# Which engine copies turned probabilities out of PSUM in a two-layer graph attention kernel

## What was changed

In each chunk ScalarE now copies items 2 and 3 whole, both halves of `ps_turn` in one instruction of 1024 columns, once the second half has been turned. For items 4 to 7 the copies stay as they were. VectorE copies nothing for items 2 and 3. TensorE, before it turns a half, waits for the copy that last read it: `moved_a` for a first half always, and for a second half `moved_a` if the item before was copied whole, else `moved_b`, which now counts four items in a chunk. The rest of the diff gives names to constants and index expressions with unchanged values, and moves VectorE's wait for the ring of `probs_turned` to every item that it copies. The diff, cut to its core:

```diff
+WHOLE = (2, 3)
+HALVED_ITEMS = TURN_ITEMS - len(WHOLE)
+HALVED_OF_FRAME = CHUNKS * HALVED_ITEMS
+def is_whole(n):
+    return n % CHUNK in WHOLE
+def halved_of(n):
+    return HALVED_ITEMS * (n // CHUNK) + sum(1 for col in range(BLOCK_ITEMS, n % CHUNK) if col not in WHOLE)
...
             def turn_probs(fr, n, off):
                 m = TURNS_OF_FRAME * off + turn_of(n)
                 pe.wait_ge(probs_ready, fr.count(ITEMS, ITEMS * off + n + 1))
-                for half, (moved, turned) in enumerate(((moved_a, turned_a), (moved_b, turned_b))):
-
-                    wait(pe, moved, fr.count(TURNS_OF_FRAME, m))
+                prev, back = before(n, 1 if n % CHUNK > BLOCK_ITEMS else BLOCK_ITEMS + 1)
+                for half, turned in enumerate((turned_a, turned_b)):
+
+                    if half == 0 or is_whole(prev):
+                        wait(pe, moved_a, fr.count(TURNS_OF_FRAME, m))
+                    else:
+                        wait(pe, moved_b, fr.count(HALVED_OF_FRAME, HALVED_OF_FRAME * (off + back) + halved_of(prev) + 1))
...
                     pe.wait_ge(moved_a, fr.count(TURNS_OF_FRAME, TURNS_OF_FRAME * off + TURN_ITEMS * (c + 1)))
-                    pe.wait_ge(moved_b, fr.count(TURNS_OF_FRAME, TURNS_OF_FRAME * off + TURN_ITEMS * (c + 1)))
+                    pe.wait_ge(moved_b, fr.count(HALVED_OF_FRAME, HALVED_OF_FRAME * off + HALVED_ITEMS * (c + 1)))
...
             def move_turned(fr, n, off):     # ScalarE
-                act.wait_ge(turned_a, fr.count(TURNS_OF_FRAME, TURNS_OF_FRAME * off + turn_of(n) + 1))
+                m = TURNS_OF_FRAME * off + turn_of(n)
+                halves = 2 if is_whole(n) else 1
+                act.wait_ge((turned_a, turned_b)[halves - 1], fr.count(TURNS_OF_FRAME, m + 1))
                 if turn_of(n) % 2 == 0:
 
-                    wait(act, pv_ready, fr.count(CHUNKS, CHUNKS * off + (turn_of(n) - PT_RING) // TURN_ITEMS + 1))
-                nc.scalar.activation(probs_turned[:, turn_of(n) % PT_RING, 0:TILES // 2, :],
-                                     ps_turn[:, 0, :].rearrange("p (k q) -> p k q", q=P), ACT.Copy)\
+                    wait(act, pv_ready, fr.count(CHUNKS, (m - PT_RING) // TURN_ITEMS + 1))
+                nc.scalar.activation(probs_turned[:, turn_of(n) % PT_RING, 0:halves * TILES // 2, :],
+                                     ps_turn[:, 0:halves, :].rearrange("p b (k q) -> p (b k) q", q=P), ACT.Copy)\
                     .then_inc(moved_a, 1)
...
             def frame(fr):                   # VectorE, once in each slot
-                    item, off = before(n, 2)
-                    if fr.has(off) and (fr.cur or off == -1):
-                        if is_block(item):
-                            turn_blocks(fr, item, off)
-                        else:
-                            move_turned(fr, item, off)
+                    item, off = before(n, TURN_LAG)
+                    if not (is_block(item) or is_whole(item)) and fr.has(off) and (fr.cur or off == -1):
+                        move_turned(fr, item, off)
+                    item, off = before(n, BLOCK_LAG)
+                    if is_block(item) and fr.has(off) and (fr.cur or off == -1):
+                        turn_blocks(fr, item, off)
```

More of the change, by code:

```diff
@@ L22 @@
 RING = 3
+TURN_LAG = 2
+BLOCK_LAG = 2
 EPS = 1e-5
@@ L38 @@
 BLOCKS_OF_FRAME = CHUNKS * BLOCK_ITEMS
+WHOLE = (2, 3)
+HALVED_ITEMS = TURN_ITEMS - len(WHOLE)
+HALVED_OF_FRAME = CHUNKS * HALVED_ITEMS
 QUADRANTS = P // HEAD
 QUADRANT_KEYS = TOKENS // QUADRANTS
-SLOT_SHUFFLE = BLOCK_ITEMS + 2
+SLOT_SHUFFLE = BLOCK_ITEMS + BLOCK_LAG
 SHUFFLE_TARGETS = {0: (0,), 1: (1,), 2: (2,), 3: (3,)}
@@ L196, in turn_of, with part_buf @@
     return TURN_ITEMS * (n // CHUNK) + n % CHUNK - BLOCK_ITEMS
+def is_whole(n):
+    return n % CHUNK in WHOLE
+def halved_of(n):
+    return HALVED_ITEMS * (n // CHUNK) + sum(1 for col in range(BLOCK_ITEMS, n % CHUNK) if col not in WHOLE)
+def part_buf(index):
+    return index % 4 // 2
 def before(n, lag):
@@ L314, in stack_dmas @@
             g, j = divmod(index, 4)
-            buf = j // 2
+            buf = part_buf(index)
             wait(eng, lo_ready, fr.projection(index, off))
@@ L335, in split_lo @@
         def split_lo(eng, fr, index, off):
-            buf = index % 4 // 2
+            buf = part_buf(index)
             eng.wait_ge(hi_ready, fr.projection(index, off))
@@ L411, in frame @@
                             elif g == 1:
-                                sp_wait(fr, shared_filled, fr.turn("P", 3, 1))
+                                sp_wait(fr, shared_filled, fr.turn("P", 3, off))
                             elif fr.cur:
@@ L636, in move_projected @@
                 scale = 1.0 if j < 2 else consts[:, (fr.odd + off) % 2, 1:2]
-                nc.scalar.activation(part_lo[:, j // 2, :], ps_shared[:], ACT.Identity, scale=scale)\
+                nc.scalar.activation(part_lo[:, part_buf(index), :], ps_shared[:], ACT.Identity, scale=scale)\
                     .then_inc(shared_drained, 1)
             def split_hi(fr, index, off):
-                buf = index % 4 // 2
+                buf = part_buf(index)
                 act.wait_ge(shared_drained, fr.turn("P", index, off))
@@ L744, in move_turned @@
             def move_turned(fr, n, off):
-                dve.wait_ge(turned_b, fr.count(TURNS_OF_FRAME, TURNS_OF_FRAME * off + turn_of(n) + 1))
-                if turn_of(n) % 2 == 0:
-                    wait(dve, pv_ready, fr.count(CHUNKS, CHUNKS * off + (turn_of(n) - PT_RING) // TURN_ITEMS + 1))
+                m = TURNS_OF_FRAME * off + turn_of(n)
+                dve.wait_ge(turned_b, fr.count(TURNS_OF_FRAME, m + 1))
+                wait(dve, pv_ready, fr.count(CHUNKS, (m - PT_RING) // TURN_ITEMS + 1))
                 nc.vector.tensor_copy(probs_turned[:, turn_of(n) % PT_RING, TILES // 2:TILES, :],
```

## The program it belongs to

```python
q = (x @ Wq.T).reshape(B, N, 12, 32)
k = (x @ Wk.T).reshape(B, N, 12, 32)
v = (x @ Wv.T + bv).reshape(B, N, 12, 32)
a = jnp.einsum('bnhd,bmhd->bhnm', q, k) * 384 ** -0.5 + encoding_bias[:, None]
pad_mask = jnp.all(a == 0, axis=-1)
a = jnp.where(pad_mask[..., None], -jnp.inf, a)
a = jnp.nan_to_num(jax.nn.softmax(a, axis=-1))
o = jnp.einsum('bhnm,bmhd->bnhd', a, v).reshape(B, N, 384)
x = _layernorm(x + o @ Wo.T + bo)
```

## Baseline

| | |
|---|---|
| median of 3 runs | 3994.44 us (3993.01 to 3998.42) |
| the profiled execution: time, span | 3995.96 us, 3994.3 us |
| PE (TensorE matmul) busy | 3797.9 us, 95% of the span |
| DVE (VectorE) busy | 3444.9 us, 86% |
| ACT (ScalarE) busy | 2772.5 us, 69% |
| POOL (GpSimd) busy | 2375.5 us, 59% |
| granted TensorE clock, mean | 0.992 of full speed |
| chain that ended last | PE 57%, DVE 13%, issue 13%, POOL 9%, DMA 5%, ACT 2% |

### Profiler output for the unedited kernel

One profiled execution on the slowest core, in us unless ns is written; L12 is line 12 of the kernel. 1 busy time (PEld: TensorE's weight loads), 2 busy tenths in 40 slices (PEclk: granted clock), 3 DMA queues, 4 the chain that ended last, 5 costly groups with the idle time before them and its releaser, 6 DMA issues.

```text
span 3994.3 us, 91833 instructions
## 1 busy us (share of the span) xinstructions
PE 3797.9 (95%) x28032; PEld 2384.3 (60%) x28032; DVE 3444.9 (86%) x5636; ACT 2772.5 (69%) x4929; POOL 2375.5 (59%) x4945
## 2 busy tenths in 40 slices
PE   6999999999999999999999999999999999999997
PEld 3666666666566665666656666666655666666654
DVE  3898888989898898988988889888888988988896
ACT  3776767767676675767767677676776867767674
POOL 2565656656566665656656666555665656656565
PEclk8999999999999999999999999999999999999999
DMA  5565656646466464655646556465564656646552
GB/s 148 140 171 123 166 142 167 180 114 175 130 160 172 125 175 124 163 160 140 173 120 165 158 138 178 117 169 151 152 168 115 171 141 165 176 120 171 138 136 72
DMA packets 366752, 596.11 MB, mean 149 GB/s; under 512 B 110352, under 2 KB 196496, under 8 KB 366224
## 3 DMA queue, kind: packets, MB, share of 16 engines
q1 hardware_dynamic: 259216, 362.07, 34.0%
q0 software_dynamic: 107008, 227.75, 22.8%
HBM read 161.56 MB, written 25.17 MB: 47 GB/s over the span
## 4 chain that ended last, share of the span: by engine, by line
PE 57%; DVE 13%; issue 13%; POOL 9%; DMA 5%; ACT 2%; DVEq 1%; SPq 1%; POOLq 0%; ACTq 0%
PE ps_turn L561 17%; PE ps_scores L548 10%; PE ps_out L588 9%; PE ps_shared L491 8%; PE ps_shared L511 6%; DVE probs_blocks L758 6%; POOL blocks_moved L357 6%; DMA blocks_moved<-probs_blocks 4%; PE ps_shared L523 4%; DVE probs L726 3%; DVE probs_turned L749 2%; PE ps_out L532 1%; ACT probs L666 1%; DVE neg_max L726 1%; SPq L333 1%
## 5 line engine op out<-in xcount | busy, mean ns | idle before, releaser
L666 ACT ACTIVATE probs<-probs,neg_max 128x1024 f32<-128x1024 f32 x1536 | 1764.2, 1149 | 692.9 <-DVE neg_max L726 683.7
L726 DVE CUSTOM_DVE_ANT_0 probs<-ps_scores,adj_sb,factors 128x1024 f32<-128x1024 f32 x1536 | 1966.1, 1280 | 170.5 <-PE ps_scores L548 81.5
L357 POOL DMA_DIRECT2D blocks_moved<-probs_blocks x3072 | 1534.2, 507 | 360.1 <-DVE probs_blocks L758 329.9
L561 PEld LDWEIGHTS ps_turn<-ident,probs 128*128 128x128 f32 x9216 | 1034.2, 141 | 514.8 <-issue 300.3
L561 PE MATMUL ps_turn<-ident,probs 128*128 128x128 f32 x9216 | 1263.0, 277 | 72.7 <-DVE probs_turned L749 62.4
L548 PE MATMUL ps_scores<-k_stack,q_stack 128*128 128x512 f32 x3072 | 1236.7, 484 | 30.4 <-issue 12.1
L675 ACT ACTIVATE probs_turned<-ps_turn 128x512 f32<-128x512 f32 x1152 | 679.9, 590 | 370.3 <-PE ps_turn L561 362.1
L749 DVE COPY probs_turned<-ps_turn 128x512 f32<-128x512 f32 x1152 | 788.4, 684 | 151.9 <-PE ps_turn L561 138.5
L588 PE MATMUL ps_out<-blocks_moved,values 128*32 128x256 f32 x3072 | 808.8, 386 | 41.4 <-DMA blocks_moved<-probs_blocks 40.7
L588 PE MATMUL ps_out<-probs_turned,values 128*32 128x256 f32 x9216 | 820.6, 387 | 0.0
L548 PEld LDWEIGHTS ps_scores<-k_stack,q_stack 128*128 128x128 f32 x3072 | 507.3, 191 | 280.3 <-issue 164.6
(11 more groups left out here) (43 smaller groups left out, 2062.5 us busy)
## 6 DMA issues: line engine op xcount, KB each, us to landing
blocks_moved<-probs_blocks POOLq DMA_DIRECT2D x3072, 64.0 KB, 2.6
adj_sb<-in_adj SPq DMA_DIRECT2D x64, 1024.0 KB, 5.5
k_stack<-part_hi SPq DMA_DIRECT2D x768, 64.0 KB, 3.3
k_stack<-part_lo SPq DMA_DIRECT2D x768, 64.0 KB, 3.2
q_stack<-part_hi SPq DMA_DIRECT2D x760, 64.0 KB, 2.3
q_stack<-part_lo SPq DMA_DIRECT2D x760, 64.0 KB, 2.0
out<-res POOLq DMA_DIRECT2D x126, 192.0 KB, 2.9
x_in<-out SPq DMA_DIRECT2D x66, 192.0 KB, 5.0
```

The lines of the kernel that those rows point to most:

```text
L357: eng.dma_start(blocks_moved[HEAD * b:HEAD * (b + 1), c % 2, a, :, :], probs_blocks[HEAD * a:HEAD * (a + 1), b, :, :])\
L561: last = nc.tensor.transpose(ps_turn[:, half, P * k:P * (k + 1)], probs[:, n % RING, HALF * half + P * k:HALF * half + P * (k + 1)], ident[:])
L666: nc.scalar.activation(probs[:, n % RING, :], probs[:, n % RING, :], ACT.Exp, bias=neg_max[:, c % 2, col:col + 1], scale=-1.0, accum_out=r ...
L726: nc.vector.tensor_tensor_reduce(out=probs[:, n % RING, :], in0=ps_scores[:, n % 2, :], in1=adj_sb[:, qt, :], scale=consts[:, fr.odd, 0:1] ...
```

## On the chip

The kernel now needs 0.93% less time.

The changed kernel took 3959.64 us (median of 4 runs, 3952.39 to 3963.57), the kernel before 3995.03 us (4 runs): a ratio of 0.9907, 95% interval 0.9895 to 0.992, or 35 us less.

The account below looks back on a forecast made before the run. TensorE, busy for 95% of the span, was taken to bound the kernel. Some 42 us won from waits for VectorE's copies, about 12 us lost to new waits and 5 us added for earlier passes gave 35 us less: 3960 us, range 3915 to 4008.

Parts of the forecast that it names:

- main mechanism: Slots 4 and 5: VectorE, late from its block turns, copies item 2 late, and TensorE stands 0.38 us before item 3's second half.
- The wait for VectorE's copies: TensorE's largest wait, 62.4 us in all, arising in slots 4 and 5; two thirds, some 42 us, taken as won.
- ScalarE's extra work: 384 copies of 1024 instead of 512 columns add some 0.55 us each, about 210 us, bringing ScalarE from 69% to 75%.
- New waits for ScalarE's longer copies: TensorE newly waits for ScalarE's longer copies, as the first half of item 3 starts later; about 12 us lost.
- VectorE's earlier passes over the scores: VectorE, relieved of copies, starts its score passes earlier; 5 us added to the gain.
- Item 3 counted as a gain like item 2: Items 2 and 3: their 384 VectorE copies are counted together in one gain of 42 us, with no separate term for item 3.
- The ceiling: TensorE, busy 95% of the span: only what it waits can be won, about 196 us or 1.0 us a chunk.
- The opposite outcome: Joint 1.1 us copies end the overlap; 0.15 us more wait for items 3 and 4 per chunk gives 4052 us; slower 0.18.

## Looking back

### Why the prediction was right, and which of its terms were not

The prediction said 3960 us; measured were 3959.64 us. Its main mechanism was right. That its sum was right to the microsecond was luck: misses in both directions cancelled. It left out a cost of 22 us, took that of the longer copies at half its size and the gain of VectorE's earlier passes at less than half, and it counted only idle time, of which 8 us went, while busy time fell by 31 us.

The main cause of the 35 us: in each chunk item 2's second half sat in PSUM until VectorE, late from its block turns, had also passed over the scores of item 4, and TensorE stood before item 3. ScalarE, free earlier, now takes that half. With item 2 alone handed over, the kernel took 3938.16 us, 56 us less than before, and TensorE's wait for VectorE's copies fell from 62.4 to 14.8 us. With VectorE kept just as busy by a stand-in turn of 0.706 us for each copy of 0.684 us, 42 of the 56 us stayed. Against this, copying item 3 whole costs 22 us by itself (4016.17 us with item 3 alone), and -56 + 22 = -34 us, against the 35 us less that were measured.

Point by point:

- **The wait for VectorE's copies.** The prediction expected two thirds of its 62.4 us to go, 42 us; 45.5 us went. Right, and in the place that it named: 53.7 of the 62.4 us stood before the second half of item 3, and none does now.
- **ScalarE's extra work.** Put at 0.55 us for each joint copy, 210 us in all; the copy took 1.010 us against 0.594 us for one of 512 columns, and ScalarE's copies grew by 164 us. Too large, without effect on the sum.
- **New waits for ScalarE's longer copies.** Put at 12 us; measured 23.3 us (4.1 to 27.4 us), so this term was about half of what it should have been. Nearly all of it, 23.1 us, stands before the first half of item 3, which item 2's joint copy holds back; before item 4, behind item 3's joint copy, there is none. With two copies of 512 columns the wait was 8.1 us and the kernel took 3941.8 us, 18 us less than with joint ones. The Trainium skill advises in Perfetto Trace Analysis, Matmuls, to rotate matmul groups through PSUM banks, so that the copy out of one overlaps the matmuls into the next. The 18 us agree with that: a joint copy gives the overlap away.
- **VectorE's earlier passes over the scores.** Put at 5 us; a stand-in that took the freed time back cost 13 us with both items and 14 us with item 2 alone. The term was too small by more than half. It is not separate from the first: with VectorE copying the two items before its pass instead of behind it, the wait for its copies fell to 18.5 us, yet the time stayed at 3992.62 us; ScalarE waited 215 us more for the passes, and TensorE waited 28 us more for ScalarE's copies. Taking the copy away from VectorE there helps with both.
- **Item 3 counted as a gain like item 2.** This step failed. VectorE's lateness hurts TensorE mainly at item 2: with only item 3 moved, the wait for VectorE's copies was 64.2 us. That kernel waited longer for the DMAs that place the block-turned items (40.7 us before, 54.7 us with item 3 alone, 54.5 us in the change), which the sum did not have. That this wait is the cost of item 3 is not shown: it was as long, 55.7 us, with both items in two copies each at 3941.8 us, and 55.2 us with items 5 and 6 in two copies each, where item 3 was as before. Why item 3 costs 22 us stays open.
- **The clock, which was not in the sum either.** After long waits for those DMAs TensorE often works at the lower of its two clock levels, 1.2 GHz, for a short stretch. In the middle of the change there are nine such stretches, and eight begin within 1.5 us of the end of such a wait; before there are six, three of them behind such a wait. In the change it idled 2.40 us up to 1953.99 and then, over the second of these windows, had a granted clock of 0.66 (start and end, length, busy us of each engine, granted clock, DMA share, GB/s):

```profile
1940.00:1953.00 13.00, 11.43 (x73) 7.71 (x72) 10.36 (x19) 11.55 (x21) 11.42 (x23) 1.00 0.60 142
1953.00:1958.00 5.00, 4.01 (x21) 2.10 (x21) 3.93 (x5) 1.51 (x4) 0.00 (x0) 0.66 0.59 175
1958.00:1965.00 7.00, 7.00 (x75) 4.13 (x74) 5.56 (x11) 3.94 (x5) 5.95 (x13) 1.00 0.99 268
```

  Away from the start and the end of the kernel, the record of the granted clock has 20.5 us at half of full speed before, 13.7 us with item 2 alone, 30.7 us in the change and 47.8 us with item 3 alone, in one execution of each. If TensorE is busy, half of each is lost, an estimate: 10, 7, 15 and 24 us. So for item 3 alone 14 us of DMA wait and 14 us of low clock stand against a measured loss of 22 us. In that trace TensorE's idle time rose by 17 us and its busy time by 4 us; the rest of the low clock's price is offset by gains that were not taken apart further. The Trainium skill, TensorE: Matmul & The Clock Gate, part 1, calls the low rate the default that activity releases. The fall to 0.66 behind an idle stretch agrees.
- **The ceiling.** The prediction held that only TensorE's 196 us of idle time could be won. Wrong as a bound: idle time fell by 8 us and busy time by 31 us. The three waits that changed most add up to the 8 us (45.5 us less, 23.3 and 13.8 us more). A wait between the two halves of an item costs its idle time and a second pipeline tail, which the profile books as busy: two broken runs of four turns took 0.66 us each, an unbroken run of eight 1.09 us, or 0.23 us less. There were 106 fewer waits for VectorE's copies, which makes 24 us, an estimate; the rest of the 31 us was not traced.
- **The opposite outcome**, 58 us more of waits for joint copies, was priced at 4052 us. Here these waits grew by 23.3 us, and the one behind VectorE went at the same time. Where the copies stand elsewhere, it occurred in part: with items 5 and 6 whole the kernel took 4038.14 us and TensorE waited 40.8 us for ScalarE's copies. With those in two copies it waited 7.0 us, and the kernel still took 4015.95 us. The place of the relief, not the 263 us taken from VectorE, made the gain.

### What to carry to other kernels

Relieve an engine in the slot in which somebody waits for it: the same 263 us taken from VectorE was worth 35 us in one pair of slots and cost 44 us in another. Try the parts of such a change one by one; here half of it, 3938.16 us, beats the whole, 3959.64 us. When an engine frees a shared buffer for another, free it in the units in which it is refilled; one instruction for both halves saved ScalarE 23.5 us of copying in all (844.2 against 867.7 us, 0.06 us each time) and cost the kernel 18 us. The half with item 2 alone, in two copies, was not tried.

### What was not expected of the hardware

A wait of 2 to 3 us in front of a weighted sum can cost more than its length. Matmuls of 128x256 that take 0.38 us elsewhere took 0.64 us right behind the 2.40 us wait, at a granted clock of 0.66 over those 5 us. In a kernel whose TensorE is busy for 95% of the span, this happens in the middle of the work, and 0.99 as the mean granted clock does not show it.
